# Scale and shift of the normalised tiles out of the transpose banks: from ScalarE to VectorE

**Profiler page.** The page is one execution under the profiler, slowest core; times in us unless marked ns, Lnnn a source line. Parts: engine busy times, 40 slices in busy tenths (PEclk is TensorE's granted clock), DMA queues, the critical chain, the costliest instruction groups (busy, mean ns, idle before and its releaser), DMA issues.

```text
span 2310.4 us, 44136 instructions
## 1 busy us (share of the span) xinstructions
PE 2157.8 (93%) x16897; PEld 1619.4 (70%) x16897; DVE 1286.2 (56%) x2433; ACT 1484.6 (64%) x3396; POOL 775.0 (34%) x729
## 2 busy tenths in 40 slices
PE   5899999989999999889997999999999979998899
PEld 3676767767676767567776887667676758776787
DVE  4878787888878788743232234445455443233331
ACT  4888888888888888862233345887888873333431
POOL 3412121171615142444354243221313153355430
PEclk9999999999999999899998999999999989999999
DMA  4001020030111111311132223101101211222211
GB/s 160 10 1 56 2 70 15 29 101 34 51 47 47 46 43 56 101 38 63 64 101 87 96 84 110 35 24 40 37 26 51 71 54 56 91 73 91 73 60 51
DMA packets 73719, 135.55 MB, mean 59 GB/s; under 512 B 8252, under 2 KB 8872, under 8 KB 73512
## 3 DMA queue, kind: packets, MB, share of 16 engines
q1 hardware_dynamic: 71784, 129.59, 17.0%
q10 hardware_dynamic: 1728, 3.15, 0.4%
HBM read 103.34 MB, written 29.36 MB: 57 GB/s over the span
## 4 chain that ended last, share of the span: by engine, by line
PE 68%; ACT 14%; POOL 7%; issue 5%; DVE 4%; DMA 2%; SPq 0%; ACTq 0%; POOLq 0%; DVEq 0%
PE psum L731 15%; PE psum L732 14%; PE psum L733 14%; PE psum L834 11%; ACT probs L1193 6%; PE psum L857 6%; PE psum L872 6%; POOL xin L592 3%; ACT xin L1162 3%; ACT pT L1187 2%; PE psum L826 2%; POOL res L614 1%; POOL rstd L590 1%; POOL w_lo L582 1%; DVE hT_lo L1047 1%
## 5 line engine op out<-in xcount | busy, mean ns | idle before, releaser
L1187 ACT ACTIVATE pT<-psum 128x512 f32<-128x512 f32 x768 | 455.4, 596 | 186.3 <-PE psum L834 183.8
L1193 ACT ACTIVATE probs<-probs,rowmin 128x512 f32<-128x512 f32 x768 | 550.4, 721 | 12.1 <-DVE rowmin L1020 10.6
L834 PE MATMUL psum<-ident,probs 128*128 128x128 f32 x3072 | 473.6, 278 | 30.8 <-ACT xin L1162 28.7
L834 PEld LDWEIGHTS psum<-ident,probs 128*128 128x128 f32 x3072 | 362.9, 142 | 148.5 <-issue 86.5
L998 DVE SCALAR_TENSOR_TENSOR probs<-psum,mask 128x2048 f32<-128x2048 f32 x128 | 293.2, 2291 | 161.3 <-PE psum L857 160.9
L1020 DVE CUSTOM_DVE_ANT_0 probs<-probs,maskadd 128x512 f32<-128x512 f32 x512 | 370.4, 767 | 3.3
L1228 ACT ACTIVATE probs<-psum,vecs 128x512 f32<-128x512 f32 x128 | 88.3, 690 | 414.0 <-PE psum L733 413.9
L872 PEld LDWEIGHTS psum<-pT,v_sb 128*32 128x32 f32 x6144 | 159.4, 111 | 158.4 <-issue 82.6
L606 POOL COPY rspread<-rinv 128x512 f32<-128x512 f32 x48 | 40.4, 841 | 634.8 <-DVE rinv L1029 634.8
L1047 DVE TENSOR_TENSOR hT_lo<-probs,hT_hi 128x512 fp32r<-128x512 f32 x128 | 94.5, 739 | 278.1 <-ACT hT_hi L1235 277.7
L592 POOL TENSOR_SCALAR xin<-xin,moments,rstd 128x512 f32<-128x512 f32 x108 | 233.3, 2160 | 11.8
(11 more groups left out here) (78 smaller groups left out, 3738.7 us busy)
## 6 DMA issues: line engine op xcount, KB each, us to landing
resid<-res SPq DMA_DIRECT2D x96, 256.0 KB, 2.0
xin<-resid SPq DMA_DIRECT2D x96, 256.0 KB, 3.1
res<-resid SPq DMA_DIRECT2D x96, 256.0 KB, 4.6
xin<-in_ctx SPq DMA_DIRECT2D x32, 256.0 KB, 4.7
w_raw<-in_L_xattn_w SPq DMA_DIRECT2D x32, 256.0 KB, 3.8
xin<-in_x SPq DMA_DIRECT2D x16, 256.0 KB, 4.3
res<-in_x SPq DMA_DIRECT2D x16, 256.0 KB, 4.5
mask<-in_mask_Bx1xSxS_ff SPq DMA_DIRECT2D x16, 256.0 KB, 2.6
```

The source lines that it names most:

```text
L834: end = nc.tensor.transpose(dst[:, kt * P:(kt + 1) * P], probs[:, n % PROBS, kt * P:(kt + 1) * P], ident[:, :])
L1187: nc.scalar.activation(pT[:, n % G, :, :].rearrange("p k q -> p (k q)"), psum[:, TRANS + e % 2, :], ACT.Copy)\
L1193: nc.scalar.activation(probs[:, n % PROBS, :], probs[:, n % PROBS, :], ACT.Exp, bias=rowmin[:, c:c + 1], scale=-1.0, accum_out=rowsum[:, c ...
```

**Old kernel.**

- median of three runs: 2311.36 us
- the profiled execution's own time: 2312.19 us
- its span in the trace: 2310.4 us
- TensorE busy: 2157.8 us, 93%
- VectorE busy: 1286.2 us, 56%
- ScalarE busy: 1484.6 us, 64%
- GpSimd busy: 775.0 us, 34%
- mean granted clock of TensorE: 0.983

**Reference program.**

```python
def layernorm(x, scale, bias):
    m = mean(x); v = mean((x - m)**2)
    return (x - m) * rsqrt(v + 1e-5) * scale + bias
def attention(q, k, v, mask):                # layer 0
    scores = q @ k.T / sqrt(32)
    scores = scores * mask - 10000.0 * (1.0 - mask)
    return softmax(scores) @ v
# layer 0: self-attention, cross-attention to ctx, MLP
x = x + attention(self: ln1(x)) @ w_ao + b_ao
x = x + attention(q: ln2(x), k, v: ctx) @ w_co + b_co
x = x + gelu(ln3(x) @ w1 + b1) @ w2 + b2
# layer 1: cross-attention to ctx (a mask of keys), MLP
x = x + attention(q: ln1(x), k, v: ctx) @ cproj_w + cproj_b
x = x + gelu(ln2(x) @ fc_w + fc_b) @ proj_w + proj_b
```

**Modification.** The scale and shift of an `"l"` tile, four instructions of 128x128 that read the bank and write `xin`, leave ScalarE's program and enter VectorE's as `tile_scale`. `"e"` tiles stay on ScalarE. In an attention slot `tile_scale` stands between the row minima 1 and 2 of the slot in which the tile is turned; a tile turned at the slot's end is scaled at the start of the next slot. In an MLP unit it stands behind `hidden_low(u, m)` and ahead of `tile_low` of the tile before. A semaphore of its own, `t_free_dve`, counts the banks that VectorE empties, and whoever waits for a bank waits for the count of the engine that empties it.

```diff
+        def wait_turned(engine, key):
+            engine.wait_ge(t_free_dve if key[0] == "l" else t_free, plan.free_no[key] + 1)
...
             def tile_high(key):
-                pool.wait_ge(t_free, t_no[key] + 1)
+                wait_turned(pool, key)
...
             def t_bank(e):
                 if e >= 2:
-                    pe.wait_ge(t_free, e - 1)
+                    wait_turned(pe, plan.entries[e - 2])
...
+            def tile_scale(key):
+                dve.wait_ge(t_done, t_no[key] + 1)
+                src = psum[:, TRANS + t_no[key] % 2, :].rearrange("p (k q) -> p k q", q=P)
+                scale, shift = norms[key[1] // B]
+                for ft in range(KT):
+                    end = nc.vector.tensor_scalar(staged(key)[:, ft, :], src[:, ft, :], vec(scale, ft), vec(shift, ft),
+                                                  ALU.mult, ALU.add)
+                end.then_inc(t_free_dve, 1)
...
@@ VectorE, attention_slot
+                if late and late[0] == "l":
+                    tile_scale(late)
...
-                for g in range(1, G):
-                    row_minimum(u, s, g)
+                row_minimum(u, s, 1)
+                if tiles_in(u, s)[0] and tiles_in(u, s)[0][0] == "l":
+                    tile_scale(tiles_in(u, s)[0])
+                row_minimum(u, s, 2)
+                row_minimum(u, s, 3)
...
@@ VectorE, turn_over
                 hidden_low(n, 4)
+                tile_scale(("l", n + 1, 0))
+                hidden_low(n, 5)
+                tile_scale(("l", n + 1, 1))
                 tile_low(("l", n + 1, 0))
-                hidden_low(n, 5)
                 tile_low(("l", n + 1, 1))
...
                 hidden_low(n, 6)
+                tile_scale(("l", n + 1, 2))
+                hidden_low(n, 7)
+                tile_scale(("l", n + 1, 3))
                 tile_low(("l", n + 1, 2))
-                hidden_low(n, 7)
                 tile_low(("l", n + 1, 3))
...
@@ VectorE, mlp_unit
                         hidden_low(u, m)
...
+                        if n < UNITS and m >= 4:
+                            tile_scale(("l", n, m - 4))
                         if n < UNITS and m >= 5:
                             tile_low(("l", n, m - 5))
...
@@ VectorE, opening
+            dve.wait_ge(vec_done, 1)
+            tile_scale(("l", 0, 0))
+            tile_scale(("l", 0, 1))
             tile_low(("l", 0, 0))
             tile_low(("l", 0, 1))
+            tile_scale(("l", 0, 2))
+            tile_scale(("l", 0, 3))
             weight_low((0, 1, 0))
...
@@ ScalarE
             def stage(key):
                 act.wait_ge(t_done, t_no[key] + 1)
                 src = psum[:, TRANS + t_no[key] % 2, :].rearrange("p (k q) -> p k q", q=P)
-                if key[0] == "e":
-                    nc.scalar.activation(staged(key), src, ACT.Copy).then_inc(t_free, 1)
-                    return
-                scale, shift = norms[key[1] // B]
-                for ft in range(KT):
-                    end = nc.scalar.activation(staged(key)[:, ft, :], src[:, ft, :], ACT.Identity,
-                                               bias=vec(shift, ft), scale=vec(scale, ft))
-                end.then_inc(t_free, 1)
+                nc.scalar.activation(staged(key), src, ACT.Copy).then_inc(t_free, 1)
...
@@ ScalarE, attention_slot
-                if amid:
+                if amid and amid[0] == "e":
                     stage(amid)
...
-                if late:
+                if late and late[0] == "e":
                     stage(late)
...
@@ ScalarE, mlp_unit
-                        if m >= 4 and u + 1 < UNITS:
-                            stage(("l", u + 1, m - 4))
```

More of the change, by code:

```diff
@@ L121, in __init__ @@
         on = [None] * 8
+        self.free_no, self.entries = {}, []
+        freed = {"act": 0, "dve": 0}
         def entry(key):
             self.t_no[key] = len(self.t_no)
+            self.entries.append(key)
+            engine = "dve" if key[0] == "l" else "act"
+            self.free_no[key] = freed[engine]
+            freed[engine] += 1
         def tile(key):
@@ L349, in xattn_program @@
         t_free = sem("t_free")
+        t_free_dve = sem("t_free_dve")
         av_done = sem("av_done")
@@ L867, in values @@
                     pe.wait_ge(norm_done, NG * body + j)
-                pe.wait_ge(t_free, t_no["p", G * quad + G - 1] + 1)
+                wait_turned(pe, ("p", G * quad + G - 1))
                 for kt in range(KT):
@@ L1031, in normalise @@
             def normalise(group):
-                dve.wait_ge(t_free, t_no["r", group] + 1)
+                wait_turned(dve, ("r", group))
                 dve.wait_ge(av_done, TT * G * (group + 1))
@@ L1285, in turn_over @@
                     hidden(n, m)
-                    stage(("l", n + 1, m - 4))
                     hidden_high(n, m)
@@ L1345, in _ @@
             act.wait_ge(vec_done, 1)
-            stage(("l", 0, 0))
-            stage(("l", 0, 1))
             opening_high(4)
             opening_high(5)
-            stage(("l", 0, 2))
-            stage(("l", 0, 3))
             opening_high(6)
```

**Estimate beforehand.** The prediction took TensorE, busy for 93% of the span, to bound the kernel. Its terms, -22 - 1.5 + 6.5 + 4 = -13 us, gave 2298.5 us; it predicted 2299 us, 2287 to 2315 in eight cases of ten.

**Outcome.** Run time went up by 1.4%.

The changed kernel takes 2344.5 us (median; 2340.75 to 2344.8 in four runs) where the kernel before takes 2311.36 us: slower by 33 us, ratio 1.0141 with a 95% interval of 1.0123 to 1.0158. The profiled execution took 2344.25 us.

A forecast was written before the change was run, and what follows sets the result against it.

The forecast's parts named there:

- the size of the scaling: VectorE's scaling of a tile in four pieces: 0.9 to 1.1 us, from a 108-column copy that took 0.26 us.
- 22 us won in the attention slots: Attention slots: TensorE's 28.7 us bank wait falls to about 10, and ScalarE's earlier deliveries give another 4 us: -22 us.
- the way to the other side: Attention slots: VectorE reaches the tile some 0.5 us later than read, the 22 us shrink to nothing: 2320 us.
- The 4 us for ScalarE's earlier deliveries: Attention slots: ScalarE, 1.5 us freer in slots with a tile, delivers earlier, worth another 4 us.
- The later minima should cost nothing: Attention slots: VectorE idles over 1 us before the next scores, so row minima delayed by the scaling cost nothing.
- +4 us for the two units that fetch weights early: MLP: tile 0's scaling stands behind a hidden low part waiting for ScalarE's weight copies: +2 us each, +4 us.
- +6.5 us for the six that add biases: MLP: tile 2's scaling comes between VectorE's stall for GpSimd and the last hidden low part: +1.1 us each, +6.5 us.
- The opening: Start of the kernel: tiles 2 and 3 no longer stand behind weight copies, a gain of about 1.5 us.
- TensorE bounds the kernel: Whole kernel: TensorE is busy for 93% of the span, so only its waits can pay.

**Why the prediction was wrong.**

The forecast was 2299 us, faster by 12 us; measured was 2344.5 us, slower by 33 us.

**The main cause.** VectorE needs 1.36 us to scale a tile out of the bank, hardly less than ScalarE's 1.50 us, and it gets to the tile late, because the instruction stands in order with the row minima that the exponentials and, behind them, TensorE wait for. Both matter. In the self and cross units it started 1.05 us after a tile was turned, in the mean, and the bank was empty 2.40 us after the turn where ScalarE had it empty after 1.60 us; in slot 8 of the third self unit it was 3.5 us instead of 1.5 us. TensorE's wait for a bank with a scaled tile rose from 28.7 to 44.3 us, and of the 32.1 us that the span grew, 26.3 us are idle time of TensorE. With the four scaling instructions replaced by one plain copy of 0.68 us at the same places, scale and shift left out, the kernel took 2298.0 us; with four plain copies, 0.875 us together, 2310.0 us; with the scaling, 1.36 us, 2344.5 us. With the work at these places, the self and cross units follow the time from turn to empty bank: 949.2 us at 1.63 us, 951.4 us at 1.60 us (the kernel before), 957.2 us at 1.90 us, 975.0 us at 2.40 us; with one plain copy on ScalarE, which starts at once, they took 935.4 us at 0.68 us. Between 0.68 and 1.36 us each microsecond of VectorE's work on tiles costs about 0.6 us of time (46.5 us for 76 us).

**The step that failed: the size of the scaling.** The forecast took 0.9 to 1.1 us a tile from a copy of 108 columns out of a bank that took 0.26 us. That was nearly right for copies: four of 128 columns took 0.875 us. It was wrong for instructions that apply a scale and a shift read per partition: 403 ns for one where a copy takes 280 ns. This alone is worth the 34.5 us between 2310.0 and 2344.5 us, and so the whole loss. It is not the whole error: with the four copies, at a duration just under the forecast's, the kernel was 2 us faster than the kernel before (2312.1 us beside it, within the noise) and not 12 us. The Trainium skill, page "Vector Engine (DVE) Microarchitecture Reference", section 5.2, gives 1.04 ns a column and some 75 ns an instruction; an estimate from it is 0.83 us for four times 128 columns. The copies agree (0.875 us), the scaling differs (1.36 us), and the measurement decides.

**The second step that failed: 22 us won in the attention slots.** The forecast let the wait for the bank fall from 28.7 to about 10 us and had ScalarE deliver earlier. In the self and cross units the change lost 23.6 us, in the keys units it won 7.8 us. Size was not the only fault: even with four plain copies the self and cross units were 5.8 us longer than before (957.2 against 951.4 us), only the keys units were shorter, by 15.8 us. VectorE's start had been read from one slot, at the end of its second minimum, half a microsecond behind the turn, as the latest case. The mean is 1.05 us behind, and in the third self unit's slot with a low part and a context part it is 2.1 us. The forecast named this as the way to the other side, a start another 0.5 us later, with 2320 us. That is the mean start that came. But it let the gain shrink to nothing only; with 1.36 us of scaling behind such a start the bank comes free 0.8 us later than before, and the 22 us became a loss. Even with four plain copies it comes free 0.3 us later (1.90 us after the turn). The 4 us for ScalarE's earlier deliveries no run shows by themselves.

**"The later minima should cost nothing" failed too.** Already in the changed kernel ScalarE waits 28.8 us for the row minima of the self and cross units, where it had waited 10.6 us. With the scaling moved ahead of the second minimum, the wait for the bank fell from 44.3 to 25.3 us, but TensorE waited 18.5 us for row minima and 13.9 us more for copied probabilities, and the kernel took 2363.5 us. VectorE's idle time before the scores was no slack for them: VectorE stood waiting for the turn (68.4 us instead of 30.7 us) with the minima behind it.

**The MLP units.** The forecast had +4 us for the two units that fetch weights early and +6.5 us for the six that add biases. The mechanism of the first was right and its size was not: +7.8 and +6.9 us. With the scaling put ahead of the hidden low part these 14.7 us came back (and 2.4 us more), but the six units that add biases lost 15 us, and the kernel took 2337.5 us. The second cost of the forecast came and was offset: the wait for the last hidden low part of a unit rose from 0.64 to 1.52 us in four of the six units (in the other two it fell from 1.70 to 1.51 us), but the wait for the one before it fell from some 1.86 to 1.05 us in all six. In sum the wait fell from 17.1 to 15.3 us and the six units changed by about -1.5 us. GpSimd's high part of tile 2 now waits for the scaling; it no longer runs beside VectorE's hidden low part, and that took 0.68 us where it had taken 1.09 us.

**The opening.** Forecast was -1.5 us, measured +0.5 us (37.6 to 38.1 us until the first scores). With four plain copies it was 35.5 us, so here too the size of the scaling was at fault.

**What held.** TensorE bounds the kernel, and what the change lost shows in its waits: 26.3 of the 32.1 us are new idle time of TensorE. The scaling behind a stalled hidden low part does cost in the two units that fetch weights early. And the loss lies where the main cause puts it: with the tiles of the self and cross units back on ScalarE these units took 951.9 us, as before, and the kernel 2319.2 us.

Left open: how much of the loss is the lower clock. TensorE's busy time, which has the slower matmuls in it, grew by 5.8 us. The time granted at 0.50 grew from 79 to 114 us; at half speed this is at most 17 us of work, an estimate from these two sums. It followed the waits and does not explain them: with the scaling ahead of the second minimum it was 89 us, and that kernel was 19 us slower than the changed one. No kernel held the clock fixed.

**What to carry to other kernels.**

Before moving an operation to another engine, take its duration from a row of the same operation with the same operands there; a copy of the same size was off by 0.5 us a tile, and that was the difference between no change and 33 us lost. A buffer is freed at the start of the freeing work plus its duration, and on an engine that works in order the start is given by what stands ahead of it, so read it in the fullest slots too and not in one slot. If an engine serves two others that both wait for it, changing the order can merely move the wait, as it did here; shorter work paid: emptying the bank in one copy of 0.59 us on ScalarE, with scale and shift left out, took the kernel before from 2312 to 2278 us.

**What the runs showed of the hardware.**

- VectorE, 128x128 out of a bank: 280 ns for a copy, 403 ns with a scale and a shift read per partition (in a row of four they start 0.20 and 0.32 us apart). One copy of 128x512: 683 ns.
- ScalarE, out of a bank: 461 ns for 128x128 with scale and shift per partition, 594 ns for a plain copy of 128x512. The Trainium skill, page "ScalarE: Activation LUTs", section "What ACT_TABLE_LOAD costs", gives 186 ns and 0.833 ns a column, and 93 ns more for each operand read per partition: 479 and 612 ns as an estimate by that rule, and the trace agrees within 4%.
- TensorE waited 2.49 us and was busy for 1.51 of 4 us; over the 3.2 us behind that it was granted 0.50 of its clock, and four transposes took 0.99 us instead of 0.60 us. The slot grew by 3.2 us. With a wait of 2.14 us in the same slot of the unit before, the clock stayed at 1.00 and the slot grew by 1.5 us.
- VectorE, a low part of 128x512: 0.68 us, and 1.09 us where GpSimd was making a high part at the same time.
